# One decoder layer on one core: keys' low parts sent ahead of the row of maxima, unused rows zeroed by ScalarE, router logits after the first maxima

### What is the reference?

```python
c_kv = x @ W_kv_down
k_rope = _rotary_apply(c_kv @ W_k_rope, cos, sin)
k = (c_kv @ W_k_up).reshape(Bb, Tt, NH, HD)
v = (c_kv @ W_v_up).reshape(Bb, Tt, NH, HD)
q = (x @ W_q).reshape(Bb, Tt, NH, HD)
scores = jnp.einsum('bqhd,bkhd->bhqk', q, k)
scores = scores + jnp.einsum('bqr,bkr->bqk', q_rope, k_rope)[:, None]
w = jax.nn.softmax(jnp.where(causal, -jnp.inf, scores / scale), axis=-1)
attn = jnp.einsum('bhqk,bkhd->bqhd', w, v).reshape(Bb, Tt, D_MODEL)

probs = jax.nn.softmax(flat @ Wr.T, axis=-1)
topw, topi = jax.lax.top_k(probs, K)          # K = 2 of 8 experts
h = jax.nn.silu(h1) * h3                      # h1, h3: flat times w1, w3
out = jnp.einsum('ned,ne->nd', y, gates)
```

### Which lines change?

Three things are moved and the constants that go with them are set anew.

1. SP sends the first half of the low parts of group g, and of the queries and keys of group g+1, ahead of group g's row of maxima instead of behind it. `FIRST` goes from 6 to 2: units for groups 2 and 3 of a batch may start at step 2 of the second pass.
2. The unused rows are zeroed by ACT, one copy of 31 x 1024 zeros per head from `qs`, in place of one POOL memset of 31 x 4096: for `kas` after the second to fifth copy of the projection, for `kbs` after the turned `x2` is copied. Batch 0 has all eight copies behind the first projections.
3. The logits stand behind the last first-maxima unit (the turn of `nmax`) instead of three units before the middle of them. ACT's exponential of the logits moves into the next batch, behind the first four exponentials of attention. `ALONE_AT`, `COUNT_AT` and `PAIRED_AT` move later by 3 to 4 steps.

```diff
-ALONE_AT = (0, 1, 3, 5, 7, 10, 12, 14)
+ALONE_AT = (0, 5, 6, 8, 10, 13, 15, 17)
-COUNT_AT, PAIRED_AT = 9, 15
+COUNT_AT, PAIRED_AT = 12, 18
-FIRST, SPARE = 6, 11
+FIRST, SPARE = 2, 11
...
-                pool.memset(kbs[KROWS:MROW, :, :].bitcast(F32), 0.0).then_inc(s_zl, 1)
-                pool.wait_ge(s_zl, 1)
...
-                    pool.memset(kas[KROWS:MROW, 0, :, :].bitcast(F32), 0.0).then_inc(s_zk, 1)
...
-                        pool.wait_ge(s_pow2, (b + 1) * 2)
-                        pool.sem_inc(s_seen, 1)
-                        pool.memset(kbs[KROWS:MROW, :, :].bitcast(F32), 0.0).then_inc(s_zl, 1)
...
+                        def free_half(h):
+                            sp.wait_ge(s_s2, (b * NG + g - 1) * N_S2 + (8 * HG if h == 0 else N_S2))
+                            load_klow(b, g, h)
+                            if g + 1 < NG:
+                                load_q(b, g + 1, h)
+                                load_k(b, g + 1, h)
+                        if g >= 1:
+                            free_half(0)
                         sp.wait_ge(s_s1r, b * NG * N_S1 + s1_at(g + 1, 0))
                         sp.dma_start(qs[MROW:P, g % 2, :, :].bitcast(F32),
                                      nmaxT[:, :].bitcast(F32)).then_inc(s_mx, 16)
                         if g >= 1:
-                            for h in range(2):
-                                sp.wait_ge(s_s2, (b * NG + g - 1) * N_S2 + (8 * HG if h == 0 else N_S2))
...
+                            free_half(1)
...
-                    fill(12, 13, 14)
+                    fill(*range(12, N_S1))
                     for hf in range(2):
                         pe.wait_ge(s_t8r, b * NT + 4 * hf + 4)
...
                         ins.then_inc(s_t9, 1)
-                    fill(*range(15, N_S1))
...
+                def zero_keys(b, h):
+                    act.wait_ge(s_pr, b * N_PROJ + QK[3] + 1)
+                    act.activation(kas[KROWS:MROW, 0, h, :], qs[KROWS:MROW, 0, h, :].bitcast(F32), ACT.Copy).then_inc(s_zk, 1)
+                def zero_klow(h):
+                    act.activation(kbs[KROWS:MROW, h, :], qs[KROWS:MROW, 0, h, :].bitcast(F32), ACT.Copy).then_inc(s_zl, 1)
...
+                def gates(b):
+                    act.wait_ge(s_le, b + 1)
+                    act.activation(lg[:, 1, :, :], lg[:, 0, :, :], ACT.Exp).then_inc(s_lex, 1)
...
+                            if ahead and g == 0 and u == 0:
+                                gates(b - 1)
...
+                        if then and 1 <= t <= HG:
+                            zero_keys(b + 1, t - 1)
...
+                    if then:
+                        act.wait_ge(s_t7, (b + 1) * NT)
+                        for h in range(HG):
+                            zero_klow(h)
                     act.wait_ge(s_t8, (b + 1) * NT)
                     act.activation(x2b[:, :, 0:D], x2[:, :, 0:D], ACT.Copy).then_inc(s_x2b, 1)
-                    act.wait_ge(s_le, b + 1)
-                    act.activation(lg[:, 1, :, :], lg[:, 0, :, :], ACT.Exp).then_inc(s_lex, 1)
```

More of the change, by code:

```diff
@@ L441, in rope_low @@
                                        ALU.subtract).then_inc(s_rs, 1)
-                def zero_keys(b):
-                    pool.wait_ge(s_pr, b * N_PROJ + QK[3] + 1)
-                    pool.sem_inc(s_seen, 1)
-                    pool.wait_ge(s_rs, b * 4 + 4)
-                    pool.sem_inc(s_seen, 1)
-                    pool.memset(kas[KROWS:MROW, 0, :, :].bitcast(F32), 0.0).then_inc(s_zk, 1)
-                    pool.wait_ge(s_zk, b + 1)
-                    pool.sem_inc(s_seen, 1)
                 for m in range(4):
@@ L455, in _ @@
                     rope_low(0, m)
-                zero_keys(0)
                 for s in s_stg:
@@ L512, in power @@
                         pool.tensor_tensor(rstd[:, k, half], ve[:, k, half], nhalf[:, half], ALU.pow).then_inc(done_sem, 1)
[L514 to L517, removed]
                     power(0, 0, s_ve1, s_pow1)
@@ L527, in batch @@
                     power(1, 1, s_ve2, s_pow2)
-                    if then:
-                        pool.wait_ge(s_t7, (b + 1) * NT)
-                        pool.sem_inc(s_seen, 1)
-                        pool.wait_ge(s_pow2, (b + 1) * 2)
-                        pool.sem_inc(s_seen, 1)
-                        pool.memset(kbs[KROWS:MROW, :, :].bitcast(F32), 0.0).then_inc(s_zl, 1)
-                        pool.wait_ge(s_zl, b + 2)
-                        pool.sem_inc(s_seen, 1)
                 batch(0, True, False)
@@ L850, in first_maxima @@
                     if n == 0:
-                        pe.wait_ge(s_zk, b + 1)
+                        pe.wait_ge(s_zk, b * HG + HG)
                         if isinstance(b, int) and b == 0:
@@ L887, in attention @@
                         if g == 0:
-                            pe.wait_ge(s_zl, b + 1)
+                            pe.wait_ge(s_zl, b * HG + HG)
                             heads_here(b, 1, 0)
@@ L1139, in heads_out, with batch @@
                     act.activation(oT[:, g, :], ps[:, 6:8, :].rearrange("p c n -> p (c n)"), ACT.Copy).then_inc(s_oT, 1)
-                def batch(b, then):
+                def gates(b):
+                    act.wait_ge(s_le, b + 1)
+                    act.activation(lg[:, 1, :, :], lg[:, 0, :, :], ACT.Exp).then_inc(s_lex, 1)
+                def batch(b, then, ahead):
                     for g in range(NG):
@@ L1185, in batch @@
                     copies(s_t8, x2T, s_t8r)
+                    if then:
+                        act.wait_ge(s_t7, (b + 1) * NT)
+                        for h in range(HG):
+                            zero_klow(h)
                     act.wait_ge(s_t8, (b + 1) * NT)
                     act.activation(x2b[:, :, 0:D], x2[:, :, 0:D], ACT.Copy).then_inc(s_x2b, 1)
-                    act.wait_ge(s_le, b + 1)
-                    act.activation(lg[:, 1, :, :], lg[:, 0, :, :], ACT.Exp).then_inc(s_lex, 1)
                 for u in range(N_PROJ):
                     proj(0, u, True)
-                batch(0, True)
+                act.wait_ge(s_zero, 1)
+                for h in range(HG):
+                    zero_keys(0, h)
+                for h in range(HG):
+                    zero_klow(h)
+                batch(0, True, False)
                 with act.Fori(1, B - 1) as b:
-                    batch(b, True)
-                batch(B - 1, False)
+                    batch(b, True, True)
+                batch(B - 1, False, True)
+                gates(B - 1)
                 act.wait_ge(s_x, (B + 1) * 16)
```

### What does the profiler show before the change?

The page is one execution under the profiler, slowest core; times in us unless marked ns, Lnnn a source line. Parts: engine busy times, 40 slices in busy tenths (PEclk is TensorE's granted clock), DMA queues, the critical chain, the costliest instruction groups (busy, mean ns, idle before and its releaser), DMA issues.

```text
span 1619.1 us, 25041 instructions
## 1 busy us (share of the span) xinstructions
PE 1377.2 (85%) x7580; PEld 955.5 (59%) x7581; DVE 789.8 (49%) x1636; ACT 623.4 (39%) x1327; POOL 359.2 (22%) x434
## 2 busy tenths in 40 slices
PE   3689999878999978999988799997359999999980
PEld 2545556655555565555556555555248888888870
DVE  3365453777544377654348655416733333333325
ACT  2124546313445521444642244462423333333323
POOL 5201112210321311132130123110332222222225
PEclk9789999968999985899998699998579999999995
DMA  4752203820331392033156113317311111111119
GB/s 148 206 94 40 40 12 96 208 54 1 74 60 42 105 184 39 16 70 50 42 157 131 40 32 62 40 42 260 101 59 53 49 49 52 50 51 49 52 39 308
DMA packets 87836, 131.80 MB, mean 81 GB/s; under 512 B 14944, under 2 KB 46944, under 8 KB 87584
## 3 DMA queue, kind: packets, MB, share of 16 engines
q1 hardware_dynamic: 74064, 100.98, 26.5%
q0 software_dynamic: 7936, 24.20, 4.4%
q10 hardware_dynamic: 5744, 5.43, 1.0%
HBM read 70.34 MB, written 40.98 MB: 69 GB/s over the span
## 4 chain that ended last, share of the span: by engine, by line
PE 70%; DVE 11%; issue 6%; DMA 4%; POOL 3%; ACT 3%; SPq 1%; ACTq 0%; POOLq 0%; DVEq 0%
PE ps L1092 13%; PE ps L777 11%; PE ps L754 9%; PE ps L792 8%; PE ps L778 8%; PE ps L1079 8%; PE ps L732 3%; PE ps L1100 2%; PE ps L758 2%; DVE nmax L1282 2%; DVE nmax L1279 2%; PE ps L1012 1%; DMA kbs<-scr_k 1%; ACT pT L1151 1%; POOL xs L485 1%
## 5 line engine op out<-in xcount | busy, mean ns | idle before, releaser
L1151 ACT ACTIVATE pT<-ps 128x512 f32<-128x512 f32 (+3 forms) x768 | 344.0, 492 | 369.0 <-PE ps L778 368.8
L777 PE MATMUL ps<-qs,kas 128*128 128x512 f32 (+2 forms) x768 | 308.8, 410 | 22.4 <-DMA kbs<-scr_k 9.3
L1282 DVE TENSOR_REDUCE nmax<-ps 128x1 f32<-128x640 f32 (+3 forms) x256 | 258.1, 1023 | 121.3 <-PE ps L758 116.6
L778 PE MATMUL ps<-qs,kbs 127*128 127x512 f32 (+2 forms) x768 | 268.1, 357 | 0.0
L754 PE MATMUL ps<-kas,qs 127*128 127x512 f32 (+2 forms) x768 | 241.8, 403 | 21.9 <-DVE nmax L1279 8.1
L777 PEld LDWEIGHTS ps<-qs,kas 128*128 128x128 f32 x768 | 150.0, 195 | 169.6 <-ACT pT L1151 119.2
L472 POOL TENSOR_SCALAR_AFFINE_SELECT pT<-pT 128x512 f32<-128x512 f32 x128 | 81.2, 634 | 664.4 <-ACT pT L1151 664.4
L1279 DVE TENSOR_REDUCE nmax<-ps 128x2 f32<-128x256 f32 (+3 forms) x128 | 103.2, 823 | 152.0 <-PE ps L758 150.4
L754 PEld LDWEIGHTS ps<-kas,qs 127*128 127x128 f32 x768 | 144.0, 211 | 54.3 <-DVE nmax L1279 17.8
L792 PE MATMUL ps<-pT,vaug 128*17 128x512 f32 (+3 forms) x1536 | 161.8, 493 | 4.4 <-POOL pT L472 4.4
L778 PEld LDWEIGHTS ps<-qs,kbs 127*128 127x128 f32 x768 | 149.9, 195 | 5.4
(11 more groups left out here) (199 smaller groups left out, 1782.4 us busy)
## 6 DMA issues: line engine op xcount, KB each, us to landing
xb<-xs SPq DMA_DIRECT2D x72, 129.0 KB, 2.1
qs<-rs SPq DMA_DIRECT2D x32, 256.0 KB, 5.6
scr_q<-stg SPq DMA_DIRECT2D x16, 512.0 KB, 2.7
scr_k<-stg SPq DMA_DIRECT2D x16, 512.0 KB, 3.8
kas<-rs SPq DMA_DIRECT2D x32, 256.0 KB, 5.8
qs<-scr_q SPq DMA_DIRECT2D x64, 128.0 KB, 5.1
kas<-scr_k SPq DMA_DIRECT2D x64, 128.0 KB, 6.1
kbs<-scr_k SPq DMA_DIRECT2D x64, 128.0 KB, 4.3
```

The source lines that it names most:

```text
L777: pe.matmul(o, kas[:, g % 2, h, j * P:(j + 1) * P], qs[:, g % 2, h, w0:q1], start=True, stop=False)
L778: pe.matmul(o, kbs[0:MROW, h, j * P:(j + 1) * P], qs[0:MROW, g % 2, h, w0:q1], start=False, stop=True).then_inc(s_s2, 1)
L1151: act.activation(pT[:, u % 2, h, 0:q1 - q0], ps[:, s2_bank(n), q0 - w0:q1 - w0], ACT.Exp, scale=ATT_SCALE).then_inc(s_exp, 1)
L1282: dve.tensor_reduce(nmax[:, k:k + 1], ps[:, slot:slot + 2, :].rearrange("p s n -> p (s n)")[:, 0:(i + 1) * P], AX.X, ALU.max, negate=True) ...
```

### How long did it take before?

| | us |
|---|---|
| median of three runs | 1624.24 |
| lowest and highest run | 1620.46, 1624.35 |
| the profiled execution | 1620.76 |
| its span, first to last instruction | 1619.1 |
| PE busy in the span | 1377.2 (85%) |
| DVE busy | 789.8 (49%) |
| ACT busy | 623.4 (39%) |
| POOL busy | 359.2 (22%) |

### What was expected?

The prediction took attention to be bound by PE, with gains only where PE stands still or runs at the lower clock. Its terms summed to 33.5 us, giving 1589 us; own range 1581 to 1600, widened to 1574 to 1610 (8 in 10).

### Faster or slower?

Change in run time: -3.0%.

The changed kernel takes 1575.58 us (median of 4 runs, 1572.91 to 1575.84) against 1624.3 before: ratio 0.9701, 95% interval 0.9683 to 0.9719, some 49 us faster. The profiled execution's span fell from 1619.1 to 1574.0 us.

The account below looks back on a forecast made before the run.

Parts of the forecast that it names:

- the rival with the clock up: PE's clock stays up with the shorter waits, also in the later hand-overs: 1576 us; chance 11%.
- A: Ends of batches 1 to 3: without POOL's memset of `kas`, PE's wait for `att` falls, +9.1 us.
- B: Second normalisation, three times: without POOL's memset of `kbs`, DVE's four L1343 get shorter, +10.1 us.
- I: ACT's copies of zeros at batch ends may delay `atth` copies, -1 us; in the prologue they cost nothing.
- The rivals on the memset and on ACT's copies: Memset isn't what stretches DVE: 1608 us, chance 4%; ACT's copies hold DVE as the memsets do: 1612 us, 3%.
- C: Changes of head group: low parts sent ahead of the row of maxima end PE's waits for `kbs`, +11.3 us.
- It just fits: At a group change the row of maxima lands by 419.2, PE being ready at 419.24; chance of late row 11%.
- H: Groups 2 and 3 of a batch: starting units at step 2 removes PE's waits for L1279, +4 us.
- F: Three hand-overs: logits moved behind the turn of `nmax`; +6.8 us at full clock, -2.5 at the lower, taken +4.
- E: Third batch's start: ACT jumps without first waiting for the logits' exponential, +1 us.
- G: First groups of batches 2 to 4: the choice of experts starts later and PE waits for it, -5 us.
- The slower rival, a choice wholly in the open: First groups of batches 2 to 4: PE's units wait for DVE's whole chain, 17.2 us per hand-over: 1635 us; chance 5%.

Follow-up runs that it names:

- the first experiment: The kernel before with only POOL's memsets of `kas` and `kbs` replaced by ACT's copies of zeros: 1596.18 us, ratio 0.9838.
- the two kernels after it: Logits in three pieces on the changed kernel, old constants, exponential of the logits at the batch's end (1554.09 us) or at the next batch's start (1554.43 us).

### Why was the prediction right, and which steps were not?

The gain was 45.1 us in the trace and 48.7 in the medians, against 33.5. The time lies outside the forecast's own 1581 to 1600 and inside 1574 to 1610 only because that range was widened for the rival with the clock up, which did not come true; that it held is in part luck.

*A, B, I: right.* Forecast 18.2; 18.5 in the changed kernel (6.3 and 12.2), 20.5 alone. PE's wait for the first `att` fell as forecast, from 9.4 to 0.4 us in the three ends, but the stretch ahead of `att` by less than 9.1: in the first batch the eight turns of `oT` there took 1.86 us at a granted clock of 0.55, and before they took 1.09 at 1.00.

```profile
291.50 1.09 PE L944 MATMUL ps<-idf,oT 128*128 128x128 f32 x8 [1.39 <-ACT oT L1139]
```

From the start of the second turn of `x2` to its second half the three ends lost 10.0 us, B's 10.1; the rest of the 12.2 lies between. The copies take 1.05 each (3.88 for four in a row) and cost nothing that can be seen. The rivals on the memset and on ACT's copies fell with the first experiment. The Trainium skill's "SBUF: two separate sides" ("SBUF — State Buffer") says that ScalarE waits for nobody and that only DVE and GpSimd share a port pair. The trace agrees: of the same 31 x 4096 zeros, those written by POOL stretch DVE's `keep` to 3.70 us, and a copy by ACT leaves the `attl` beside it at 0.42.

*C: right.* 11.3 forecast, 13.0 in the groups. The waits were all of the 9.3; what came back in the three groups at the lower clock was 2.4, forecast 2; another 1.4 came in the first groups, where nothing was forecast. "It just fits" for the row of maxima was right: 0.2 to 0.4 us of wait at the second group of the first batch in the kernels with the loads ahead, none in the changed kernel and none at that of the second batch.

*H: the step that failed.* "PE waits 8.1 us in 21 places ... +4" took the burst of units for the whole cost, and half of it. The gap that `FIRST` leaves has two ends: steps 0 to 5 without a unit, where PE waits for ACT, and the burst of step 6, where it waits for DVE. The waits for ACT stood among PE's waits before, and the prediction didn't count them:

```profile
PE ps L777 <- ACT pT L1151: 6.7, 21, 0.6
```

5.8 of these 6.7 us lay in the second and third groups, and 6.5 of the 8.1 for DVE. With `FIRST` 2 those for DVE go whole and those for ACT fall to 2.6; a group takes 1.9 us less, 15 in all. And it holds only with the loads ahead: alone, the same constant cost 7 us. The prediction counted H as a term of its own; it is worth something only behind C.

*F, E and G: right in sum, by other amounts.* Forecast 4, 1 and -5, so nothing; measured nothing, as 17.2 less 10.3 less 6.4 against the kernel without part 3. F was forecast between the higher and the lower clock; all three hand-overs ran at the lower one, with logits of 6.8 us, which the prediction had named as a sign of being wrong ("logits of 7 us behind the turn in all hand-overs"). F alone, from the logits in the middle to the logits behind the turn with all else equal, gave 4.5 us in the hand-overs of the traces, near its 4. G's mechanism shows as forecast: the first maximum ends 6.4 us behind the first product (5.7 worked out), a PE wait of 1.2. The slower rival, a choice wholly in the open, isn't there. E can't be told apart: ACT's first exponential of the third batch comes 1.24 us behind the first product and not 2.55, but so it does in two kernels that leave the exponential of the logits where it was.

*The clock.* The rival with the clock up named nearly the time that was measured, 1576, for a reason that is not true: in the hand-over, where it expected the higher clock, it fell to 0.50 to 0.53. The time came from H instead. Between traces the hand-overs with logits in the middle and the old constants took 74.6 to 82.2 us with the same products on PE. That is half of why the parts don't add up: parts 2 and 1 took 25.9 and 25.1 us off the span alone and 42.0 together, 9.0 short, of which 4.5 lie in the hand-overs. What decides the level there was not settled.

*The start of the program.* The first product of attention came 2.9 us earlier, where term I counted nothing. In the kernels with the same start it came at 100.7 to 105.7, so this is a difference between executions.

### What carries over to other kernels?

A program that waits at two places in a row can hide that both have one cause: here a gap in PE's filler work made it wait first for its consumer (ACT) and then for its supplier (DVE), and starting the filler earlier paid only once its operands were loaded earlier. So try the enabling edit and the constant that uses it together, and each alone. Work that is short but stands as one block on a path goes into the waits that are there anyway, in pieces of their size: here that gave 16 us over the block behind the turn, where the theory had 8 and a higher clock came with it; moving the whole block together with the choice gave nothing.

### What did the runs show of the hardware?

A POOL memset of 31 x 4096 held DVE's `keep` for as long as it ran (3.70 us instead of 0.48); ACT copies of 31 x 1024 left the DVE instructions beside them at their length (`attl` 0.42 us). The products of 8 columns took 6.8 us for 32 rows at the lower clock as one block behind the turn; with the logits in pieces the 16 rows there took 1.88, and the clock of the whole stretch was 0.74 to 0.88 instead of 0.50 to 0.53. In the two kernels after it the stretch ran at 0.78 to 0.88 too, though the 16 rows took 3.42 at the lower clock in four of the six hand-overs. PE's busy time does not tell the level: in the second hand-over of the changed kernel PE was busy 22.95 of 25.34 us, all at 0.50. The granted clock of the hand-over also differs where the edit is far from it: in the one trace with `FIRST` turned back to 6 and nothing else, the stretch to the turn took 15.4 to 16.4 us instead of 17.4 to 17.7. As that was the fastest of six executions, this may be chance.
